# Who copies the turned slots, and in what order, in the last groups of a Mamba and mixture-of-experts layer

## The edit

From group 24 on (`TURNED_BY_ACT`) the copy of the turned slots is ScalarE's and has a semaphore of its own, for which TensorE waits. In the last fourteen steps VectorE sums the tile of tokens ahead of the copy of results, where it did so behind it; ScalarE does the scaling of the second results and the copy of the slots ahead of the Silus, and the last normalisation behind them as before.

```diff
+    TURNED_BY_ACT = TAIL_FROM + 2
...
+        def slots_turned(gr):
+
+            return ("slots_turned", gr + 1) if gr < TURNED_BY_ACT else ("slots_turned_late", gr + 1 - TURNED_BY_ACT)
...
-                    on.wait_ge("slots_turned", gr + 1)
+                    on.wait_ge(*slots_turned(gr))
...
+            def turned(gr):
+                on.wait_ge("slotsT", gr + 1)
+                on.wait_ge("routed_hidden", 2 * (gr - len(slotsT)) + 2)
+                cols = slice(0, len(slot_tiles(gr)) * P)
+                e.activation(slotsT[gr % len(slotsT)][:, cols], dve_ring.bank("slotsT", gr)[:, cols], ACT.Copy).then_inc(S["slots_turned_late"])
...
+                s = tail_step(gr)
+                if s is not None:
+                    second_scaled(s)
+                if TURNED_BY_ACT <= gr + 2 < GROUPS:
+                    turned(gr + 2)
                 if gr + 1 < GROUPS:
                     routed_silu(gr + 1)
-                s = tail_step(gr)
                 if s is not None:
-                    by_token(s)
+                    last_norm(s)
...
             def turned(gr):
+                if gr >= TURNED_BY_ACT:
+                    return
...
-            def routed_group(gr):
+            def routed_group(gr, beside=lambda: None):
                 if gr + 2 < GROUPS:
                     turned(gr + 2)
                     pick_w1(gr + 2)
+                beside()
                 on.wait_ge("routed_down", gr + 1)
...
             for gr in range(GROUPS_IN_LOOP, GROUPS):
                 if gr == GROUPS_IN_LOOP:
                     gates_before()
-                routed_group(gr)
+                t = tail_step(gr)
+                if t is not None:
+
+                    routed_group(gr, lambda: sum_of_tokens(t))
+                    by_token(t)
+                else:
+                    routed_group(gr)
```

More of the change, by code:

```diff
@@ L37 @@
     "rate", "dt_exp", "chunk_decays", "step_decay", "rows_copied", "xbc_raw", "xbc_silu", "z_silu", "xdt", "g_squares", "bt",
-    "gT_copied", "x1", "x2", "xn", "xnT_copied", "hidden_silu", "routed_silu", "gate_exp", "second_scaled",
+    "gT_copied", "x1", "x2", "xn", "xnT_copied", "hidden_silu", "routed_silu", "gate_exp", "second_scaled", "slots_turned_late",
     "dt_raw", "chunk_sums", "rows_turned", "xbc", "z", "token_major", "gram", "state_add", "y_out", "gT",
@@ L407, in released @@
                 "router": ("logits", n + 1), "rank": ("rows_taken", 3 * n + 1), "out": ("y_sum", kept_upto(n)) if n % CPB else ("gated", n + 1),
-                "slotsT": ("slots_turned", n + 1), "down": ("routed_out", n + 1),
+                "slotsT": slots_turned(n), "down": ("routed_out", n + 1),
                 "gram": ("state", n - 1) if n >= 2 else ("mix", n + 1),
@@ L918, in routed_silu, with second_scaled @@
                     e.activation(hidden_r[n2 % len(hidden_r)][:, cols], act_ring.bank("routed", n2)[:, cols], ACT.Silu).then_inc(S["routed_silu"])
-            def by_token(s):
-                scaled = (s,) if s < NM else (NM, NM + 1) if s == NM else (s + 1,)
-                for m in scaled:
+            def second_scaled(s):
+                for m in (s,) if s < NM else (NM, NM + 1) if s == NM else (s + 1,):
                     if m < NT:
@@ L929, in by_token, with last_norm @@
                             e.activation(picked[b][1][:, c, :], picked[b][1][:, c, :], ACT.Copy, scale=pick_v[:, 4 * m + c, 1:2]).then_inc(S["second_scaled"])
+            def last_norm(s):
                 if 0 <= s - 2 < NT:
@@ L1478, in roots, with sum_of_tokens @@
                     e.scalar_tensor_tensor(shift[:, u, 0, :], mv[:, 4 * u:4 * u + 4, 0], -1.0, rstd[:, u, 0, :], ALU.mult, ALU.mult).then_inc(S["shift"])
+            def sum_of_tokens(t):
+                b = t % len(picked)
+                on.wait_ge(f"picked{b}", 32 * (t // len(picked) + 1))
+                on.wait_ge("shared_added", t + 1)
+                on.wait_ge("gate", GATE_STEPS)
+                for n in range(4):
+                    c = 4 * t + n
+                    e.scalar_tensor_tensor(x[:, c, :], picked[b][0][:, n, :], pick_v[:, c, 0:1], x[:, c, :], ALU.mult, ALU.add).then_inc(S["routed_added"])
+                on.wait_ge("second_scaled", 4 * t + 4)
+                on.wait_ge("routed_added", 5 * t + 4)
+                e.tensor_tensor(x[:, 4 * t:4 * t + 4, :], x[:, 4 * t:4 * t + 4, :], picked[b][1], ALU.add).then_inc(S["routed_added"])
             def by_token(t):
@@ L1486, in by_token @@
                 if t < NT:
[L1487 to L1496, removed]
+                    if t >= TAIL_BESIDE:
+                        sum_of_tokens(t)
                     on.wait_ge("routed_added", 5 * t + 5)
@@ L1576, in vector_program @@
                     gates_before()
-                routed_group(gr)
+                t = tail_step(gr)
[4 more added lines that the diff above has]
+                    routed_group(gr)
                 if gr == GROUPS_IN_LOOP:
                     gates_behind()
-                t = tail_step(gr)
-                if t is not None:
-                    by_token(t)
             for t in range(TAIL_BESIDE, NT + 3):
```

## The program it belongs to

```python
x = _layernorm(x + mamba(x))          # projections, causal convolution, state scan, gated norm, out projection
x = _layernorm(x + ffn(x))
# ffn, for every token:
gates = softmax(x @ router_w)                     # 14 routed experts
top_v, top_i = top_k(gates, 2)                    # two experts per token, weights normalised to sum 1
routed = silu((rms(x) * rms_w[e]) @ w1[e]) @ w2[e]   # hidden width 256
out = sum of the two routed results, weighted, + two shared experts
```

## Where the time went without the edit

| | before |
|---|---|
| median of 3 runs | 727.88 us (725.39 to 728.44) |
| the profiled execution | 727.58 us, span 725.8 us |
| mean granted TensorE clock | 0.956 |
| VectorE busy, 650 to 680 us | 27.60 of 30 us |
| ScalarE busy, 650 to 680 us | 14.90 of 30 us |
| TensorE matmuls busy, 650 to 680 us | 22.75 of 30 us, granted clock 0.89 |
| GpSimd busy, 650 to 680 us | 19.60 of 30 us |
| VectorE copy of turned slots, L1389, 560 to 710 us | 22 of 656 ns |
| VectorE copy of results, L1412, 560 to 710 us | 25 of 670 ns |
| ScalarE Silu, L918, 560 to 710 us | 47 of 583 ns |
| ScalarE scaling of the second result, L929 | 393 ns each, four to a tile |

### One profiled run, no edit

One profiled execution on the slowest core, in us unless ns is written; L12 is line 12 of the kernel. 1 busy time (PEld: TensorE's weight loads), 2 busy tenths in 40 slices (PEclk: granted clock), 3 DMA queues, 4 the chain that ended last, 5 costly groups with the idle time before them and its releaser, 6 DMA issues.

```text
span 725.8 us, 14722 instructions
## 1 busy us (share of the span) xinstructions
PE 624.5 (86%) x4299; PEld 533.9 (74%) x4299; DVE 597.6 (82%) x1758; ACT 445.1 (61%) x1225; POOL 493.0 (68%) x545
## 2 busy tenths in 40 slices
PE   5987788999999999999999999799797878577830
PEld 4775666778888888888888888688697778567730
DVE  4899989999999999999999989654846543588975
ACT  4785597787787787787787766263223222246555
POOL 1144435788788788788788787647777777766661
PEclk9999999999999999999999999899999999798875
DMA  8641111222222222212222210823433333665436
GB/s 323 205 131 44 31 47 45 55 59 56 66 56 58 67 58 55 66 57 56 66 57 57 64 34 28 304 53 81 113 86 98 105 99 111 167 189 168 154 99 231
DMA packets 62638, 70.76 MB, mean 97 GB/s; under 512 B 10335, under 2 KB 45285, under 8 KB 62304
## 3 DMA queue, kind: packets, MB, share of 16 engines
q1 hardware_dynamic: 52656, 52.79, 25.8%
q0 software_dynamic: 8608, 16.87, 6.8%
q10 hardware_dynamic: 1296, 0.16, 0.1%
HBM read 48.55 MB, written 23.01 MB: 99 GB/s over the span
## 4 chain that ended last, share of the span: by engine, by line
PE 45%; DVE 19%; issue 14%; POOL 11%; ACT 4%; DMA 4%; SPq 2%; DVEq 0%; POOLq 0%; ACTq 0%
POOL returned L600 9%; PE bank L791 6%; PE bank L858 6%; PE bank L800 6%; PE bank L774 5%; DVE xbcT_area L1118 4%; DVE decay_area L1126 3%; PE bank L855 3%; PE bank L807 3%; PE bank L845 3%; PE bank L759 3%; PE bank L862 3%; PE bank L766 2%; POOL dispatched L659 2%; PE bank L842 2%
## 5 line engine op out<-in xcount | busy, mean ns | idle before, releaser
L600 POOL DMA_INDIRECT returned<-xT,slots_in x141 | 141.5, 1004 | 55.5 <-issue 41.0
L659 POOL DMA_INDIRECT dispatched<-rows,row_u x128 | 145.5, 1137 | 31.8 <-issue 31.6
L1118 DVE SCALAR_TENSOR_TENSOR xbcT_area<-raw,conv_w,xbcT_area 128x512 f32<-128x512 f32 x162 | 125.4, 775 | 2.7 <-ACT xbcT_area L973 2.6
L726 PE MATMUL bank<-xT 128*128 128x128 f32 x564 | 77.1, 293 | 26.0 <-DVE xT L1401 25.4
L726 PEld LDWEIGHTS bank<-xT 128*128 128x128 f32 x564 | 71.8, 206 | 29.3 <-DVE xT L1401 23.7
L1126 DVE TENSOR_TENSOR_SCAN decay_area<-decay_area,ident_heads 128x512 f32<-128x512 f32 x64 | 85.9, 1343 | 0.0
L944 ACT ACTIVATE zs<-bank 128x256 f32<-128x256 f32 x64 | 24.4, 381 | 98.0 <-PE bank L759 97.9
L918 ACT ACTIVATE raw<-bank 128x512 f32<-128x512 f32 (+1 forms) x71 | 40.2, 587 | 70.1 <-PE bank L726 64.8
L907 ACT ACTIVATE x<-x,shift,rstd 128x128 f32<-128x128 f32 x128 | 59.2, 500 | 30.3 <-DVE shift L1478 30.3
L746 PE MATMUL bank<-xbcT_area,raw 128*128 x564 | 73.8, 287 | 1.2 <-ACT raw L918 1.2
L647 POOL TENSOR_TENSOR state_kept<-state,whole 128x256 f32<-128x256 f32 x56 | 51.2, 914 | 33.2 <-DVE state L1144 20.3
(11 more groups left out here) (229 smaller groups left out, 1503.5 us busy)
## 6 DMA issues: line engine op xcount, KB each, us to landing
decay_area<-decay_rows SPq DMA_DIRECT2D x64, 256.0 KB, 3.3
slots_in<-dispatched SPq DMA_DIRECT2D x141, 64.5 KB, 2.2
hid<-returned SPq DMA_DIRECT2D x18, 256.0 KB, 3.6
xT<-xT_dram SPq DMA_DIRECT2D x8, 512.0 KB, 8.0
x<-x_dram SPq DMA_DIRECT2D x8, 512.0 KB, 7.5
out_dram<-x SPq DMA_DIRECT2D x16, 256.0 KB, 4.3
xT<-returned SPq DMA_DIRECT2D x14, 256.0 KB, 4.1
returned<-xT,slots_in POOLq DMA_INDIRECT x141
```

The costliest lines, as they stand in the source:

```text
L600: e.indirect_dma_start(returned, bass.IndirectOffsetOnAxis(ap=slots_in[sb_][:, n, D:ROW].bitcast(U32), axis=0), slots_out[b][:, n * P:(n + ...
L659: e.indirect_dma_start(dispatched, bass.IndirectOffsetOnAxis(ap=row_u[t % 2][:, m:m + 1], axis=0), rows[t % 3][:, k, c4, :], None).then_in ...
L726: mm = e.matmul(bank[:, off:off + P], w1_now[b][:, k * P:(k + 1) * P], slotsT[gr % len(slotsT)][:, n % 4 * P:(n % 4 + 1) * P], start=True, ...
L1118: e.scalar_tensor_tensor(o, r[:, n:n + W], conv_w[:, k, TAPS - 1 - n:TAPS - n], o, ALU.mult, ALU.add).then_inc(S["conv"])
```

## Timing with the edit

Change in run time: +0.19%.

| | before | after |
|---|---|---|
| median of 35 runs each | 727.52 us | 729.08 us |
| ratio after to before, 95% interval | | 1.0019 (1.0009 to 1.0028) |
| the profiled execution | 727.58 us, span 725.8 | 727.69 us, span 725.9 |

What follows compares the result with a forecast made beforehand. VectorE together with ScalarE was taken to bound the kernel from about 640 to 695 us. The last pair's shift, 3 us earlier to 2 us later, plus 2.9 us behind it gave 0 to +5, likeliest +3: 731 us, range 724 to 735.

Steps and rivals of the forecast that it cites:

- The direction: Whole kernel: predicted 731 us; slower by over 0.5% at chance 0.43, within 0.5% 0.42, faster by over 0.5% 0.15.
- the loss at the end: Last groups: GpSimd's last return near T + 17 instead of T + 14.1, 2.9 us later; everything after it hangs on it.
- the early groups' returns: Early groups from 24 on: waiting for picked rows, first landing at 624.4, puts GpSimd's returns back by 1 to 2.5 us.
- the length of a pair of groups: Last fourteen steps: 11.9 us by VectorE's cycle alone or about 13.2 us by TensorE's late results, against 12.91 before.
- likeliest case: Sum of the last pair's shift and the later end: +3 us within 0 to +5, giving 731 us.
- TensorE's chain: Each pair: hidden matmuls start near T + 3.9, take 3.40, down matmuls end 2.07 later; results near T + 9.7.
- VectorE's chain: Each pair: 12.9 less 1.06 for Silus, less 0.6, plus 0.6 for the copy of results, making 11.9 us.
- The strongest way to the other side: TensorE at full clock: hidden matmuls about 2 us, pairs 11.7 us, end's delay partly absorbed, 723 us; no separate chance given.
- GpSimd's gap: At 698 us, among the last returns: GpSimd's own 2.02 us gap would absorb part of the end's delay.

## Afterwards

### Why the prediction was wrong in size

**What was measured, and its main cause.** The kernel went from 727.52 to 729.08 us. The last fourteen steps end with a train of indirect DMAs by GpSimd, and all that follows hangs on its last one. With the sum of the tile in front of it, VectorE's copy of group 33's results starts 3.65 us behind the shift after group 32 (a shift is the instruction that ends the roots of a pair of tiles, one to each pair of groups) instead of 0.56, and GpSimd's first return of that group 5.11 us behind it instead of 2.01. The rest of the train is as long as before (12.07 and 12.08 us). That is 3.10 us lost once, at the end. The pairs of groups before it gave back 4 x 0.37 = 1.48 us. The other kernels bear this out: in the three with the sum ahead of the copy in every group the last return comes 17.2, 17.3 and 18.3 us behind that shift, in the three with the sum behind the copy 14.1, 14.3 and 14.4 us, wherever the slots were copied and wherever the scaling stood. With the old order restored in groups 33 to 35 alone it was 15.7 us, the last return came 1.47 us earlier, counted from ScalarE's first scaling of a routed row, and the kernel took 727.1 us. Only half of the loss came back because the copy of group 34 then waited 3.82 us for TensorE.

**The direction and the loss at the end were right.** The prediction had the last return move from 14.1 to about 17 us behind the shift, by the copy behind the sum. Measured: 14.09 and 17.18 (706.74 - 689.56). It also had the early groups' returns put back by their wait for the routed rows: GpSimd did stand idle for 1.40 and 1.67 us there, but the shift after group 24 came no later (16.66 us from the first scaling, 16.70 before).

**The step that failed is the length of a pair of groups.** The prediction took either about 12 us (VectorE's own chain) or 13.2 us (TensorE at half clock behind ScalarE's late slots), and put the shift after group 32 between 3 us earlier and 2 us later. Its likeliest case left that shift about where it was, which is a pair of 12.9 us that neither chain gives. It came 1.5 us earlier; pairs took 12.51, 12.96, 12.44 and 12.38 us. So 731 us was too high by 1.9 us, most of it from here. Two terms were mis-sized:

- *TensorE's chain was taken too long.* Results were expected 9.7 us behind the shift, though the terms given for it (3.9, 3.40 and 2.07) add up to 9.4. The down matmuls ended 9.1, 9.1, 7.5 and 8.9 us behind it in the four pairs; the fourth is 684.13 + 1.95 - 677.18. With the 3.4 us from the copy of the results to the next shift, as predicted, 9.1 gives the 12.51 us of the first pair. ScalarE's copy of the slots lets the hidden matmuls start at 3.64 us, not 3.9. They were assumed at half clock in every pair, 3.40 us: they took 3.65, 2.71, 2.02 and 3.48. The Trainium skill (TensorE: Matmul & The Clock Gate, What's actually happening) names two states of the array's clock, 1.2 and 2.4 GHz. The trace agrees for three of the four runs of matmuls: a granted clock of 1.00 where they took 2.02 us, and 0.53 and 0.56, close to the lower level, where they took 3.65 and 3.48; in that of 2.71 the mean was 0.72, between the two. Half clock did not make a pair longer here: 12.38 us with it, 12.44 without.
- *VectorE's chain was taken too short,* 11.9 us where the pair at full clock took 12.44. In every even group the copies of the experts' weights now wait 0.52 to 0.53 us. By the kernel's text, registers are loaded from a table there; that these loads are the wait is argued from the text, not tried. TensorE is hardly the cause, since the wait is the same behind hidden matmuls at full and at half clock. Where the turned slots are copied on VectorE right in front, that wait is at most 0.32 us. One pair, the second, was held up otherwise: its picked rows landed late and VectorE waited 0.83 us for them (12.96 us); with the old order in the last three groups alone it waited 0.69 us at the same place (12.81 us).

**Why taking 0.66 us a group off VectorE bought nothing.** VectorE was busy 91% of the pairs before (47.29 of 51.8 us), and that figure misled. What counted was the order of three in-order engines. With the copy of the slots put back on VectorE the pairs took 12.38 us, against 12.57 with it on ScalarE. The two copies of a pair had only filled time in which VectorE would wait anyway: 0.65 us more of wait for ScalarE's scaling, and the 0.52 us in front of the weights. The gain of the pairs comes from two moves that need each other. The scaling ahead of the Silus takes VectorE's sum from 4.07 to 3.04 us behind the shift, but delays TensorE, which needs the Silus: alone it gave pairs of 14.14 us and 731.0 us in all. Part of that is the clock granted to TensorE, 0.79 over its four pairs against 0.90 before; how much the order alone would cost was not separated. The sum ahead of the copy fills the time until TensorE's results are there, but puts the copy into VectorE's chain: alone it gave 13.24 us and 732.3 us. Together 12.38. The prediction put TensorE's late results and the copy behind the sum down as two costs and did not see that the second hides the first.

**The strongest way to the other side** was that TensorE keeps its full clock and pairs take 11.7 us. In the one pair that ran its hidden matmuls at full clock, 12.44 us was the length, so this way was closed by VectorE's chain. GpSimd's gap of about 2 us behind the first return of group 33 absorbed nothing of the delay: it stood there again, 2.17 us.

### What to carry to other kernels

When several engines each work in program order, an instruction that is moved ahead on one of them delays all that stood there: write down for one full period when each engine's result is asked for and when it is there, and test moves in pairs, since two that lose 3.7 and 5.1 us alone can be almost neutral together (0.5 us, the slots being copied where they were). An order that suits the steady state can be wrong for the last groups, where the next stage has no backlog left and starts at once on what it is given; there, feed the engine that sets the end first. And compare two profiled runs from an event ahead of the change: here equal spans hid a loss of 1.9 us. Even so, a total from one trace was off the medians by up to 1.4 us in most of these kernels and by 3.2 us in one.

### What the runs showed of the hardware

- GpSimd left a gap of 2.0 to 2.2 us between the first and the second return of group 33, with no wait that the profile shows, in before (2.02) and after (2.17), and in four of the five other kernels (2.02 to 2.17). It is not there in the kernel in which that group's returns followed at once on the ones before. Its cause was not tried.
- The length of TensorE's idle stretch did not by itself foretell the clock: behind 2.80 us of idleness 16 matmuls took 2.02 us, behind 2.76 us in the kernel before the same work took 3.40.
- With VectorE asking for TensorE's results ahead of its sum, every pair was as long as TensorE's chain plus 5.44 us, in eight pairs of two kernels, whose chains ran from 8.19 to 10.31 us with the order and the granted clock (0.79 and 0.83 over the four pairs). With the sum first, the pair at half clock (12.38 us) was no longer than that at full clock (12.44 us).
- ScalarE copied the 128x512 slots out of PSUM in 0.57 us, VectorE in 0.66 to 0.68 us.
